# A decoder layer on one core: another order of the cross attention units, and lows taken earlier at the change of pairs

## The edit

The table TICKS gives way to a list of units in the order of TensorE, with their banks. Time in it is counted by length of unit, and the delays of the other engines (HOPS) are in the same measure. Units of the second, third and fourth batch stand closer together, and the last weighted sum of self attention (`weighted`) comes after m1. Loads and first splits of the feed-forward weights hang on the ends of units, and three SBUF tensors change places. The down weights of steps 0 and 1 (`pair_rows`) are split before the first step. The products of step 0 wait for the bank they take, one by one. At the change of pairs, `renewed` moves on ScalarE and VectorE, and on GpSimd the fourth set of sums moves ahead of `pair_rest`.

```diff
-TICKS = [(256, "m0:0"), (257, "c2:3 c3:4"), (259, "m1:1"), (261, "r15:0 t4:5 t5:6"), (262, "m2:3"), (263, "e4:1 e5:0"),
-         (264, "m3:4"), (265, "e6:1 e7:0"), (266, "o12:3"), (267, "o13:4 t6:5"), (268, "o14:0 t7:6"), (269, "a4:7 a5:2"),
...
+CHAINS = ("m0:0 c2:3 c3:4 m1:1 AV r15:0 t4:5 t5:6 m2:7 e4:3 e5:4 m3:0 e6:1 e7:2 c4:5 c5:6 t6:7 t7:3 a4:4 a5:0 o12:1 a6:2 a7:5 o13:6 "
+          "e8:7 e9:3 o14:4 e10:0 e11:1 m4:2 o15:5 t8:6 t9:7 a8:3 a9:4 m5:0 u0:1 u1:2 c6:5 c7:6 a10:7 a11:3 t10:4 t11:0 m6:1 "
+          "u2:2 u3:5 e12:6 e13:7 m7:3 e14:4 e15:0 m8:1 u4:2 u5:5 t12:6 t13:7 t14:3 t15:4 u6:0 a12:1 a13:2 m9:5 u7:6 u8:7 "
+          "a14:3 a15:4 m10:0 u9:1 u10:2 u11:5 m11:6 u12:7 u13:2 m12:3 m13:4 m14:0 m15:1")
+LENGTHS = {"c": 6, "e": 3, "t": 2, "a": 2, "u": 2, "r": 2, "m": 12, "o": 12}
...
-HOPS = {"c": ((1, 2, 3), (0, 0, 1)), "t": ((1, 2), (0, 1)), "a": ((1, 2), (0, 1)), "u": ((1, 2), (0, 1)),
-        "e": ((1, 2, 3), (0, 1, 2)), "m": ((1, 2, 3), (0, 1, 2)), "o": ((1, 2, 3, 5), (0, 0, 1, 2)), "r": ((1,), (0,))}
+HOPS = {"c": ((1, 2, 3), (1, 4, 8)), "t": ((1, 2), (1, 4)), "a": ((1, 2), (1, 4)), "u": ((1, 2), (1, 4)),
+        "e": ((1, 2, 3), (1, 5, 10)), "m": ((1, 2, 3), (1, 9, 15)), "o": ((1, 2, 3, 5), (1, 1, 9, 15)), "r": ((1,), (1,))}
...
+    chain, t = [], SCORES
+    for name in CHAINS.split():
+        if name == "AV":
+            t += 10
+            continue
+        key, at = name.split(":")
+        chain.append(((key[0], int(key[1:])), t, (3 * KT if key[0] in "mo" else 4 if key[0] in "taur" else LENGTHS[key[0]],), int(at)))
+        t += LENGTHS[key[0]]
...
+LOAD_W, SUM_W = (ENDS["c", 7] + 2, ENDS["a", 11] + 2, ENDS["m", 11] + 1, ENDS["m", 13]), (ENDS["e", 15] + 4, ENDS["m", 11] + 4)
+SPLIT_W1, SPLIT_W2, SPLIT_LOW_W = (ENDS["m", 8] - 3, ENDS["m", 11] + 4), (ENDS["t", 15] + 2, ENDS["m", 12]), (ENDS["m", 8] + 2, ENDS["m", 12])
+SPLIT_DN = (ENDS["a", 15] + 8, ENDS["a", 15] + 12)
...
@@ VectorE, pair_step @@
             dve.tensor_tensor(u3[:], pair_bank(h, "p7"), u2[:], ALU.add).then_inc(u3_done, 1)
+            if h == TURN:
+                for n in (2, 3):
+                    renewed(n)
             dve.wait_ge(product_done, made(h, "p2"))
             dve.tensor_tensor(pair_bank(h, "p2"), pair_bank(h, "p2"), p1[:], ALU.add).then_inc(gate_a_done, 1)
             if h == TURN:
-                for n in (2, 3):
+                for n in (4, 5):
                     renewed(n)
...
             dve.tensor_tensor(pair_bank(h, "p3"), pair_bank(h, "p3"), u2[:], ALU.add).then_inc(gate_b_done, 1)
             if h == TURN:
-                for n in (8, 9):
+                for n in (10, 11):
                     renewed(n)
...
@@ GpSimd, pair steps @@
+            if h == TURN:
+                next_sums(3)
             pair_rest(h, 0)
-            if TURN - 3 <= h <= TURN:
+            if TURN - 3 <= h < TURN:
                 next_sums(h - TURN + 3)
```

More of the change, by code:

```diff
@@ L54 @@
 AV, RECIPS, NORMALIZE, SPLIT_O = 20, 21, 25, 26
-BEGIN, END = -29, SCORES + 48
+BEGIN = -29
 SPLIT_W = {(1, 0): (-22, -20), (2, 0): (-8, -8)}
@@ L59 @@
 SPLIT_X = (27, 28, 34, 35)
[L62 to L66, removed]
 CROSS = [(("c", 0), 224, (6,), 0), (("c", 1), 228, (6,), 0), (("t", 0), 232, (4,), 1), (("e", 0), 234, (3,), 0),
@@ L71 @@
          (("t", 3), 250, (4,), 2), (("a", 3), 252, (4,), 1)]
-TICKS = [(256, "m0:0"), (257, "c2:3 c3:4"), (259, "m1:1"), (261, "r15:0 t4:5 t5:6"), (262, "m2:3"), (263, "e4:1 e5:0"),
[7 rows of a table removed]
-FIRST_PAIR = [("X2", n) for n in range(ST)] + [("T", 0), ("T", 1), ("B22", 0), ("B22", 1)] + [("T", n) for n in range(2, 2 * ST)]
-LENGTHS = {"c": 6, "e": 3, "t": 4, "a": 4, "u": 4, "r": 4, "m": 3 * KT, "o": 3 * KT}
-HOPS = {"c": ((1, 2, 3), (0, 0, 1)), "t": ((1, 2), (0, 1)), "a": ((1, 2), (0, 1)), "u": ((1, 2), (0, 1)),
-        "e": ((1, 2, 3), (0, 1, 2)), "m": ((1, 2, 3), (0, 1, 2)), "o": ((1, 2, 3, 5), (0, 0, 1, 2)), "r": ((1,), (0,))}
+CHAINS = ("m0:0 c2:3 c3:4 m1:1 AV r15:0 t4:5 t5:6 m2:7 e4:3 e5:4 m3:0 e6:1 e7:2 c4:5 c5:6 t6:7 t7:3 a4:4 a5:0 o12:1 a6:2 a7:5 o13:6 "
[3 rows of a table added]
+LENGTHS = {"c": 6, "e": 3, "t": 2, "a": 2, "u": 2, "r": 2, "m": 12, "o": 12}
+FIRST_PAIR = ([("X2", n) for n in range(ST)] + [("T", 0), ("T", 1), ("B22", 0), ("T", 2), ("T", 3), ("B22", 1)] +
+              [("T", n) for n in range(4, 2 * ST)])
+HOPS = {"c": ((1, 2, 3), (1, 4, 8)), "t": ((1, 2), (1, 4)), "a": ((1, 2), (1, 4)), "u": ((1, 2), (1, 4)),
+        "e": ((1, 2, 3), (1, 5, 10)), "m": ((1, 2, 3), (1, 9, 15)), "o": ((1, 2, 3, 5), (1, 1, 9, 15)), "r": ((1,), (1,))}
 OPERANDS = {"A11": 0, "A12": 1, "A22": 2, "S1": 3, "S2": 4, "S3": 5, "S4": 6}
@@ L130, in units @@
             out.append((("o", ST * b + s), TILES * G * b + (75, 79, 91, 95)[s], (3, 3, 3, 3)))
[L131 to L137, removed]
+    chain, t = [], SCORES
[6 more added lines that the diff above has]
+        t += LENGTHS[key[0]]
+    late = {unit[0] for unit in chain}
+    out = [unit + (pj_bank(unit[0], unit[1]),) for unit in out if unit[0] not in late] + CROSS + chain
     return sorted(out, key=lambda unit: unit[1])
@@ L145 @@
 ENDS = {key: start + len(counts) - 1 for key, start, counts, _ in UNITS}
+ENDS.update({key: start + LENGTHS[key[0]] - 1 for key, start, _, _ in UNITS if start >= SCORES})
+LAST_AV = ENDS["m", 1] + 1
+END = ENDS["m", B * ST - 1] + 30
 CONTEXT = [unit[0] for unit in UNITS if unit[0][0] in "ceatmu"]
+LOAD_CONTEXT, SPLIT_CONTEXT = (196, 229, 248, ENDS["c", 3] + 10), (207, 244, 254, ENDS["a", 7] + 3)
+LOAD_X1, STORE_X1 = (221, 230, 246, ENDS["o", 15] + 18), ENDS["o", 15] + 17
+LOAD_W, SUM_W = (ENDS["c", 7] + 2, ENDS["a", 11] + 2, ENDS["m", 11] + 1, ENDS["m", 13]), (ENDS["e", 15] + 4, ENDS["m", 11] + 4)
+SPLIT_W1, SPLIT_W2, SPLIT_LOW_W = (ENDS["m", 8] - 3, ENDS["m", 11] + 4), (ENDS["t", 15] + 2, ENDS["m", 12]), (ENDS["m", 8] + 2, ENDS["m", 12])
+SPLIT_DN = (ENDS["a", 15] + 8, ENDS["a", 15] + 12)
+SUMS = (ENDS["m", 4] + 17, ENDS["m", 5] + 17, ENDS["u", 5] + 2, ENDS["u", 8] + 2)
 def hop(key, k):
@@ L209, in program @@
         set_even = cross_set(second, 0)
-    f_raw = [sb("f_raw0", [P, 2 * KT * P + E])]
+    f_raw = [sb(f"f_raw{n}", [P, 2 * KT * P + E]) for n in range(NR)]
     wop_hi0, wop_lo0 = sb("wop_hi0", [P, 7, 2 * P], F32R), sb("wop_lo0", [P, 7, 2 * P], F32R)
-    wsum, p1 = sb("wsum", [P, 4, 2 * P]), sb("p1", [P, S])
     wop_hi1, wop_lo1 = sb("wop_hi1", [P, 7, 2 * P], F32R), sb("wop_lo1", [P, 7, 2 * P], F32R)
+    t3_next, p1 = sb("t3_next", [P, ST, 2 * P]), sb("p1", [P, S])
     u2, u3, th, half, gated, gated_b = (sb(n, [P, S]) for n in ("u2", "u3", "th", "half", "gated", "gated_b"))
-    f_raw.append(sb("f_raw1", [P, 2 * KT * P + E]))
     xb = [sb(f"xb{b}", [P, ST, E]) for b in range(B - 1)]
@@ L218, in program @@
         set_odd = cross_set(third, 1)
-    gates = [[sb("g_hi0", [P, 4, S], F32R), sb("g_lo0", [P, 4, S], F32R)]]
-    t3_next = sb("t3_next", [P, ST, 2 * P])
-    gates.append([sb("g_hi1", [P, 4, S], F32R), sb("g_lo1", [P, 4, S], F32R)])
     downs = [[sb(f"dn_hi{n}", [P, 2, E], F32R), sb(f"dn_lo{n}", [P, 2, E], F32R)] for n in range(2)]
+    wsum = sb("wsum", [P, 4, 2 * P])
+    gates = [[sb(f"g_hi{n}", [P, 4, S], F32R), sb(f"g_lo{n}", [P, 4, S], F32R)] for n in range(2)]
     xb.append(sb("xb3", [P, ST, E]))
@@ L453, in weights @@
             elif h == 1:
-                full(sp, ("m", 3 * ST - 1))
+                full(sp, ("a", 3 * KT - 1))
+                sp.wait_ge(cqklo_done, 2 * (B - 1))
             else:
@@ L519, in _ @@
                     context(n)
-            for h in range(2):
+            for h in range(4):
                 if t == LOAD_W[h]:
@@ L528, in _ @@
                 sp.dma_start(x1_dram[(B - 1) * P:B * P, :], res[:]).then_inc(x1_stored, 16)
-        for h in range(2, NH):
+        for h in range(4, NH):
             weights(h)
@@ L715, in _ @@
                 transposes(t - LAG)
-            if t >= AV and (t - AV) % TILES == 0 and (t - AV) // TILES < GROUPS:
-                weighted((t - AV) // TILES)
+            for n in range(GROUPS):
+                if t == (TILES * n + AV if n < GROUPS - 1 else LAST_AV):
+                    weighted(n)
         def product(h, name):
             later = h == HT
+            if h == 0 and name != "p3":
+                emptied(pe, BANKS[(3, 4, 0, 1, 5, 6)[ORDER.index(name)]][-1])
             if name == "p1":
@@ L724, in product @@
                 if h == 0:
-                    pe.wait_ge(z2_done[0], 3 * ST + 1)
                     pe.wait_ge(t2lo_done, ST)
@@ L733, in product @@
                 if h == 0:
-                    pe.wait_ge(z2_done[0], 3 * ST + 2)
                     pe.wait_ge(t2lo_done, len(FIRST_PAIR))
@@ L741, in product @@
                 pe.wait_ge(woplo_done, 4 * h + 4)
-                if h == 0:
-                    pe.wait_ge(z2_done[0], 3 * ST + 3)
-                else:
+                if h:
                     pe.wait_ge(gate_read, twice(h - 1, 0))
@@ L748, in product @@
```

(50 more changed lines are left out.)

## The program it belongs to

```python
x = _layernorm(x + _L0_attn_ref(x, ...))        # 16 heads of 32, RoPE, causal
x = _layernorm(x + _L0_xattn_ref(x, ctx_1024, ...))
x = _layernorm(x + _L0_ffn_ref(x, ...))         # silu(x Wg^T) * (x Wu^T), 2048 hidden

def _L0_xattn_ref(teacher_logits, teacher_features, Wq, bq, Wk, bk):
    query = jnp.einsum('bnc,dc->bnd', teacher_features, Wq) + bq
    key = jnp.einsum('bnc,dc->bnd', teacher_features, Wk) + bk
    energy = jnp.einsum('bnd,bmd->bnm', query, key)
    attention = jax.nn.softmax(energy, axis=-1)
    return jnp.einsum('bln,bmn->blm', teacher_logits, attention)
```

## Baseline

| what | value |
|---|---|
| median of 3 runs | 1024.39 us (1022.35 to 1025.18) |
| profiled execution | 1025.04 us, span 1023.3 us |
| PE (TensorE) busy | 953.6 us (93%) |
| DVE (VectorE) busy | 731.9 us (72%) |
| POOL (GpSimd) busy | 591.1 us (58%) |
| ACT (ScalarE) busy | 516.1 us (50%) |
| PE on the chain that ended last | 75% |

### Its profile

How to read it: one execution, slowest core, us unless ns; L and a number is a source line. 1 busy time by engine, 2 the same in 40 slices (tenths; PEclk the granted TensorE clock), 3 DMA queues, 4 the chain that set the end, 5 groups by cost and what they waited for, 6 DMA issues and landing times.

```text
span 1023.3 us, 16192 instructions
## 1 busy us (share of the span) xinstructions
PE 953.6 (93%) x5272; PEld 767.1 (75%) x5272; DVE 731.9 (72%) x1592; ACT 516.1 (50%) x1150; POOL 591.1 (58%) x641
## 2 busy tenths in 40 slices
PE   7888999999998978898889999999879999999997
PEld 5666877787776756777668888888667878888885
DVE  5666777778776776766668777777666787777777
ACT  4566776777776675455543333333432354333332
POOL 2566646655755433455747655667743776656644
PEclk9987999999999999999999999999999999999999
DMA  5965676855865760020011111011000114111102
GB/s 218 251 172 155 186 181 158 249 135 155 232 170 145 197 237 20 2 83 32 32 62 41 53 62 62 32 62 62 31 32 32 62 40 136 62 62 45 49 31 83
DMA packets 40739, 105.20 MB, mean 103 GB/s; under 512 B 4944, under 2 KB 5072, under 8 KB 38608
## 3 DMA queue, kind: packets, MB, share of 16 engines
q1 hardware_dynamic: 40656, 104.16, 34.4%
HBM read 78.98 MB, written 25.17 MB: 102 GB/s over the span
## 4 chain that ended last, share of the span: by engine, by line
PE 75%; POOL 7%; DVE 6%; ACT 5%; issue 4%; DMA 3%; SPq 0%; POOLq 0%; DVEq 0%; ACTq 0%
PE pd L704 26%; PE pj L652 13%; PE pj L704 10%; PE pg L704 5%; PE pu L704 5%; PE pv L695 4%; PE ps L652 4%; PE ps L667 3%; PE pb L680 2%; PE pa L680 2%; ACT prob L895 1%; POOL raw L1435 1%; DVE prob L1150 1%; POOL raw L1440 1%; POOL raw L1444 1%
## 5 line engine op out<-in xcount | busy, mean ns | idle before, releaser
L1150 DVE CUSTOM_DVE_ANT_0 prob<-ps,mask 128x512 f32<-128x512 f32 (+3 forms) x256 | 124.8, 489 | 92.4 <-PE ps L667 86.1
L895 ACT ACTIVATE prob<-prob,nmax 128x512 f32<-128x512 f32 (+3 forms) x256 | 144.0, 563 | 87.6 <-DVE nmax L1150 85.8
L667 PE MATMUL ps<-ks,qs 128*128 128x256 f32 (+2 forms) x256 | 106.6, 418 | 6.2 <-DVE nmax L1150 4.5
L1597 POOL TENSOR_TENSOR g_lo<-gated,g_hi 128x512 fp32r<-128x512 f32 x32 | 49.5, 1546 | 94.6 <-ACT g_hi L994 94.6
L1435 POOL TENSOR_TENSOR raw<-raw,cos 128x512 f32<-128x512 f32 x32 | 42.2, 1319 | 98.0 <-DVE pj L1132 82.0
L1280 DVE TENSOR_TENSOR xb<-pd,xb 128x512 f32<-128x512 f32 x116 | 79.4, 686 | 26.6 <-PE pd L704 26.6
L1590 POOL TENSOR_TENSOR wop_lo<-wsum,wop_hi 128x512 fp32r<-128x512 f32 x64 | 81.5, 1295 | 3.8 <-ACT wop_hi L983 3.8
L704 PE MATMUL pd<-dn_hi,g_hi 128*128 128x512 f32 x244 | 76.0, 393 | 5.5 <-DVE xb L1280 2.1
L994 ACT CAST g_hi<-gated 128x512 fp32r<-128x512 f32 x32 | 19.9, 622 | 114.1 <-DVE gated L1335 114.1
L704 PE MATMUL pd<-dn_lo,g_hi 128*128 128x512 f32 x244 | 75.8, 392 | 0.0
L704 PE MATMUL pd<-dn_hi,g_lo 128*128 128x512 f32 x244 | 75.8, 392 | 0.0
(11 more groups left out here) (410 smaller groups left out, 2838.4 us busy)
## 6 DMA issues: line engine op xcount, KB each, us to landing
f_raw<-in_w_ffn SPq DMA_DIRECT2D x32, 768.0 KB, 4.1
qs<-qk_scratch SPq DMA_DIRECT2D x64, 256.0 KB, 4.7
ks<-qk_scratch SPq DMA_DIRECT2D x60, 256.0 KB, 7.2
qk_scratch<-qk_hi SPq DMA_DIRECT2D x32, 256.0 KB, 2.0
qk_scratch<-raw SPq DMA_DIRECT2D x32, 256.0 KB, 2.1
res<-in_x SPq DMA_DIRECT2D x4, 1024.0 KB, 6.1
x_scratch<-res SPq DMA_DIRECT2D x4, 1024.0 KB, 5.4
xb<-x_scratch SPq DMA_DIRECT2D x4, 1024.0 KB, 4.8
```

The costliest lines, as they stand in the source:

```text
L667: pe.matmul(ps[:, t % 2, 0:w], qs[n % 2][:, r, s * P:(s + 1) * P], ks[n % 2][:, r, 0:w], start=True, stop=True).then_inc(s_done, 1)
L895: act.activation(prob[:, t % PROBS, 0:w], prob[:, t % PROBS, 0:w], ACT.Exp, bias=nmax[:, n % 2, i:i + 1], scale=-1.0, accum_out=rsum[:, n ...
L1150: dve.tensor_tensor_reduce(prob[:, t % PROBS, 0:w], ps[:, t % 2, 0:w], mask[:, S - w:S], -D ** -0.5, 3e38, ALU.add, ALU.min, accum_out=nma ...
L1597: pool.tensor_tensor(lo, (gated, gated_b)[b][:], hi.bitcast(F32), ALU.subtract).then_inc((glo_done, glo_b_done)[b], 1)
```

## On the chip

The kernel now needs 2.9% less time.

The changed kernel takes 994.53 us (median of 4 runs, 992.91 to 997.95), the kernel before 1024.79 us beside it (4 runs, 1022.35 to 1026.57). The ratio is 0.9711 with a 95% interval of 0.9678 to 0.9743: 30.3 us faster, more than twice the 12 us forecast.

The account below looks back on a forecast made before the run. TensorE was taken to bound the kernel, so only its idle gaps could shrink: 8 us around the chains and 4 us at the change of pairs, 12 of 1024.4 us, gave 1012.4 us, 8 times in 10 between 1003 and 1021 us.

Parts of the forecast that it names:

- Only these 25.5 us of gaps can shrink: TensorE's idle time, 16.3 us from 400 to 535 us and 9.2 us from 725 to 770 us; no matmul is removed.
- two stretches: 400 to 535 us (last attention groups, cross attention, first weight steps) and 725 to 770 us: TensorE idle 16.3 and 9.2 us.
- The chains: From 400 to 535 us: some 6 of 8.5 us of waits go, and some 2 of the remaining 7.8 us: 8 us.
- The change of pairs: From 725 to 770 us: each low moves ahead of a later product on VectorE; 4 us of 8.1 us of waits back.
- the half: From 725 to 770 us: half of the 8.1 us that TensorE stands behind VectorE's lows comes back, 4 us.
- ScalarE's copies ahead of the lows keep the rest: From 725 to 770 us: of 8.1 us of waits behind lows, what remains after 4 us come back stays with ScalarE's copies.
- the turn: The change of pairs, 725 to 770 us, where 4 us of 8.1 us of waits were expected back.
- The strongest way to the other side: New banks tie an energy or transpose to a slower chain; 8.5 us of waits double: about 1029 us; slower by over 0.3% 0.10.

## Review

### Why the prediction was wrong: right way, less than half the size

The change made the kernel 30.3 us faster (1024.8 to 994.5 us, ratio 0.9711), and the forecast was 12 us, in a range of 1003 to 1021 us that does not hold the time. **The main cause of the measured outcome is the new order of work of VectorE, ScalarE and GpSimd at the change of pairs: put alone into the kernel before, it took 15.4 us off (1009.0 against 1024.5 us).** The other parts, also alone, took 9.0 us (the chains with the earlier weights) and 5.7 us (the first context split moved by five slots).

- **"Only these 25.5 us of gaps can shrink" (TensorE's idle time in two stretches): wrong.** The kernel gained 30.3 us. A gap outside both stretches gave 5.7 us of it. And TensorE's busy time fell by 13.7 us for the same matmuls: 5.3 us of it by chance at the start, where nothing was changed, but 4.2 us at the change of pairs (39.0 against 34.8 us for the same 176 matmuls). Some of its waits are followed by a stretch at half clock, in which a pair of 128x512 matmuls takes 1.05 us and not 0.62. The profile counts these as busy. The bound on the gain, read from idle time alone, was too low.
- **The chains, sized at 8 us (6 of 8.5 us of named waits, 2 us of the rest): right in size, in part by luck.** Alone they gave 9.0 us. The named waits closed altogether, 8.5 us and not 6, but two new ones of 5.8 and 3.3 us opened, which take more than that; the prediction had said only that closed waits let others show. Between the last score and the first product of the network the traces differ by 5.7 us: idle time fell from 14.1 to 10.7 us, and busy time by 2.3 us for the same 535 matmuls, the latter for a reason that stays open. A further 3.8 us lie in the steps of the network behind, where waits of 1.4, 1.2, 0.4 and 0.3 us shrank to one of 0.3.
- **The change of pairs, sized at 4 us: the mis-sized term, measured at 15.4 us.** The step that failed is the half: of 8.1 us of waits behind lows only half was expected back, as "ScalarE's copies ahead of the lows keep the rest". ScalarE's copies kept next to nothing: with the edits of this place alone, TensorE's waits behind lows fell to 0.5, 0.4 and 0.3 us, where they had been 8.1 us and one more of 1.1 us. In the new kernel its idle time over 45 us fell from 9.2 to 1.2 us, with ScalarE busy for only 20.2 us. That is 8.0 us in place of 4. Two more things were not counted. The change also moves a pair of additions ahead of VectorE's wait for the fourth product in step 16. This removes a 2.1 us wait of TensorE, and alone it gave 5.2 us (4.2 us at its own place). And behind the waits for the lows, as behind that for the addition, stood a stretch at half clock (granted clock 0.83 over 10 us, or 1.7 us each).
- **The move on GpSimd was read in the diff and given no weight.** It is worth 6.3 us: with all edits of the turn but this one the kernel gained 9.1 us in place of 15.4, and TensorE waited 5.75 us for sums that stood behind a tile gated later. In the kernel before, this delay was hidden under VectorE's lows; the sums were done 0.15 us before they were used.
- **The split of the first context batch, 202 to 207, was not counted at all: 5.7 us.** It acts in self attention, outside both stretches. Two splits on GpSimd (1.3 and 2.4 us) stood ahead of a rotary addition; ScalarE, in its fixed order, stood 4.8 us for it ahead of the exponentials, and TensorE 3.4 us for a copy of ScalarE. The run that shows the 5.7 us moves ScalarE's casts for the split as well, so GpSimd's share in them is read from the trace and not shown by itself. The Trainium skill, "GPSIMD Engine Reference", section "4.1 Engine selection", puts two-input elementwise work on GpSimd at about twice VectorE's time. The trace agrees: 1.29 us against 0.69 us for a 128x512 subtraction.
- **The strongest way to the other side**, a chain tied to a slower one, did occur in part: TensorE now waits 5.8 us for a low of the network's operands, which VectorE takes only after it has stood 7.6 us for ScalarE. With the other new wait it makes 9.1 us against the 8.5 us that closed, and not the 17 us that this way had foreseen.

Most of the error, 11.4 us, is in the turn; the context split is 5.7 us and the chains 1.0 us, together 18.1 us, and the forecast missed by 17.9.

### What to carry to other kernels

Price a wait of TensorE by its length and by what the matmuls behind it take. Here a wait of 2.1 us was worth 4 to 5 us (4.2 at its own place, 5.2 by the medians), and one of 3.4 us was worth 5.7. When a fixed order of work on several engines is changed, look for the second engine that is nearly as late as the one which the waits view names, as the move of one alone makes it the new wait. Read every number in a diff against the timeline of its own place, also those outside the stretch that the change is about.

### What the hardware showed that was not expected

- Short waits were enough for a low clock, but not each time. With a single 2.1 us wait in a stretch otherwise full, the granted clock was 0.83 over those 10 us in three kernels (the one before, the one with the edits of the turn but not the moved additions, and the changed one with turn and split put back), and 1.00 once the wait was gone. In the kernel with only the context split moved the same wait of 2.11 us was there and the clock stayed at 1.00. So the cost of such a wait varies by up to 1.7 us. Four waits of 1.4 to 2.1 us between 735 and 750 us likewise had a stretch at 0.83 behind them, and three of 0.5 us or less, with the turn edited alone, had none.
- Gains that lie hundreds of microseconds apart added up as far as can be measured (30.1 us singly, 30.3 us together, each part known to some 2 us), although each part shifts all that follows in time.
- Removing the one wait and its half clock explains 3.8 us. From the first transpose of the second pair to the first product of step 17 the moved additions took 3.9 us off with the other edits of the turn and 4.2 us without them, so the trace bears this out. The medians gave 5.1 and 5.2 us; the rest, some 1 us, lies outside that place and within what the runs of one kernel spread over (1017.49 to 1021.24 us).
